# A token's two expert rows summed by an accumulating load on GpSimd's queue instead of a GpSimd addition

**Profiler page.** The page is one execution under the profiler, slowest core; times in us unless marked ns, Lnnn a source line. Parts: engine busy times, 40 slices in busy tenths (PEclk is TensorE's granted clock), DMA queues, the critical chain, the costliest instruction groups (busy, mean ns, idle before and its releaser), DMA issues.

```text
span 400.2 us, 8791 instructions
## 1 busy us (share of the span) xinstructions
PE 373.9 (93%) x2646; PEld 340.0 (85%) x2647; DVE 270.2 (68%) x760; ACT 226.6 (57%) x471; POOL 223.7 (56%) x258
## 2 busy tenths in 40 slices
PE   2999999999999999998999979999999999999951
PEld 2889888898989888896878869999999999978851
DVE  4667597878878787675878734555565555524896
ACT  4863866659393847637373315667766677552210
POOL 4102415766576675756576400666766677762990
PEclk9999999999999999999999979999999999999986
DMA  8998341533507072956664757876555665366996
GB/s 268 386 288 255 146 183 56 223 122 129 216 27 292 23 290 94 401 217 237 211 227 141 233 132 221 268 230 186 167 184 168 192 187 173 110 242 251 413 406 271
DMA packets 43898, 84.72 MB, mean 212 GB/s; under 512 B 6617, under 2 KB 30814, under 8 KB 42336
## 3 DMA queue, kind: packets, MB, share of 16 engines
q1 hardware_dynamic: 36384, 66.94, 49.4%
q0 software_dynamic: 6912, 16.93, 11.4%
q10 hardware_dynamic: 576, 0.53, 0.4%
HBM read 46.06 MB, written 40.40 MB: 216 GB/s over the span
## 4 chain that ended last, share of the span: by engine, by line
PE 76%; DVE 7%; DMA 6%; issue 4%; POOL 4%; ACT 2%; SPq 1%; DVEq 0%; POOLq 0%; ACTq 0%
PE bank L1180 62%; PE bank L1405 4%; PE bank L1288 3%; PE bank L1187 3%; PE bank L1429 2%; POOL rows_by_expert L553 2%; DMA cx<-rows_by_expert 2%; DVE res_middle L1133 2%; DMA wv<-in_L_attn_Wv 1%; DMA y<-y_by_token 1%; POOL y_by_token L585 1%; DMA rows_by_expert<-xn,slot 1%; DVE res_early L1133 1%; DVE xn L945 1%; PE bank L1230 1%
## 5 line engine op out<-in xcount | busy, mean ns | idle before, releaser
L585 POOL DMA_INDIRECT y_by_token<-cy,dest x80 | 78.9, 986 | 57.4 <-ACT cy L788 30.8
L553 POOL DMA_INDIRECT rows_by_expert<-xn,slot x64 | 63.0, 985 | 21.6 <-issue 20.6
L618 ACT ACTIVATE xn<-x,shift,rstd 128x256 f32<-128x256 f32 (+1 forms) x64 | 33.2, 590 | 40.6 <-POOL shift L541 40.6
L1180 PE MATMUL bank<-we_hi,cxT_hi 128*128 x160 | 47.8, 299 | 1.3 <-DVE cxT_lo L820 1.3
L1180 PE MATMUL bank<-we_hi,cxT_lo 128*128 x160 | 46.0, 287 | 0.0
L1180 PE MATMUL bank<-we_lo,cxT_hi 128*128 x160 | 45.9, 287 | 0.0
L533 POOL TENSOR_SCALAR var_eps<-mean_var 128x4 f32<-128x4 f32 x16 | 3.8, 236 | 61.7 <-DVE mean_var L840 61.4
L1180 PE MATMUL bank<-v_hi,pT_hi 128*128 128x256 f32 x128 | 36.9, 288 | 0.0
L1180 PE MATMUL bank<-v_lo,pT_hi 128*128 128x256 f32 x128 | 36.1, 282 | 0.0
L1180 PE MATMUL bank<-v_hi,pT_lo 128*128 128x256 f32 x128 | 36.1, 282 | 0.0
L788 ACT ACTIVATE cy<-bank,gate 128x256 f32<-128x256 f32 x80 | 31.4, 475 | 6.0 <-PE bank L1180 3.5
(11 more groups left out here) (229 smaller groups left out, 1211.5 us busy)
## 6 DMA issues: line engine op xcount, KB each, us to landing
cx<-rows_by_expert SPq DMA_DIRECT2D x80, 130.0 KB
y<-y_by_token SPq DMA_DIRECT2D x16, 512.0 KB, 9.7
we_hi_dram<-we_hi_part SPq DMA_DIRECT2D x7, 768.0 KB, 3.9
x<-in_L_attn_x SPq DMA_DIRECT2D x8, 512.0 KB, 7.9
x_dram<-x SPq DMA_DIRECT2D x8, 512.0 KB, 3.2
x2T_dram<-x2T_a SPq DMA_DIRECT2D x3, 1024.0 KB
we_hi<-we_hi_dram SPq DMA_DIRECT2D x1, 3072.0 KB, 11.6
we_raw<-in_L_ffn_Wg SPq DMA_DIRECT2D x16, 128.0 KB, 3.4
```

The costliest lines, as they stand in the source:

```text
L553: g.indirect_dma_start(rows_by_expert, bass.IndirectOffsetOnAxis(ap=slot[par][:, c:c + 1], axis=0), xn2[par][:, c % NT, :], None).then_inc ...
L585: g.indirect_dma_start(y_by_token, bass.IndirectOffsetOnAxis(ap=dest[m][:, s:s + 1], axis=0), cy[m % 2][:, s, :], None, bounds_check=2 * T ...
L618: last = a.activation(dst[:, j, 0:D], src, ACT.Identity, bias=shift[k][:, j:j + 1], scale=rstd[k][:, j:j + 1])
L1180: last = t_.matmul(dst, l, r, start=(n == 0), stop=(n == 3 * len(terms) - 1))
```

**Starting point.**

- median of 3 runs: 402.43 us (402.14 to 405.6)
- the profiled execution's own time: 402.35 us
- its span: 400.2 us
- TensorE / VectorE / ScalarE / GpSimd busy: 373.9 / 270.2 / 226.6 / 223.7 us
- last indirect store of expert rows issued: 361.87 us
- 16 loads of expert rows issued: from 364.52 us, over 7.63 us
- one indirect store of 128 rows, GpSimd's time (L585, x80): 986 ns
- the 7 final stores of batches 0 to 6 issued: 373.19 to 395.54 us
- one final store of 512 KB from `res_early`, issue to landing: 7.4 us (median)

**Task.**

```python
x = x + att(layernorm(x))            # softmax(q k^T) * norm @ v
h = layernorm(x).reshape(4096, 256)
shared = silu(h @ Sg) * (h @ Su) @ Sd
topk_p, topk_i = top_k(softmax(h @ Wr), 2)
routed = sum over the token's two experts e:  p_e * (silu(h @ Wg[e]) * (h @ Wu[e]) @ Wd[e])
out = x + routed + shared
```

**Patch.** The best row of batches 0 to 6 is no longer loaded into `y[1]` by SyncE and added by GpSimd. When the second row has landed in `y[0]`, GpSimd issues a DMA that loads the best row and adds it into `y[0]`. Each batch has its own semaphore for that. Batch 7 is as before, except for the order in which loads are issued.

```diff
             def load_y(b):
-                for k, rows in enumerate([y_second, y_best]):
-                    sp.dma_start(y[k][:, b, :, :].rearrange("p j d -> p (j d)"), rows[ORDER[b]])\
-                        .then_inc(S["y_last" if b == B - 1 and k == 1 else f"y_in{b}"], 16)
+                sp.dma_start(y[0][:, b, :, :].rearrange("p j d -> p (j d)"), y_second[ORDER[b]])\
+                    .then_inc(S[f"y_in{b}"], 16)
+                if b == B - 1:
+                    sp.dma_start(y[1][:, b, :, :].rearrange("p j d -> p (j d)"), y_best[ORDER[b]])\
+                        .then_inc(S["y_last"], 16)
...
             for b in range(B - 1):
-                pool.wait_ge(S[f"y_in{b}"], 32)
-                rows = [y[k][:, b, :, :].rearrange("p j d -> p (j d)") for k in range(K)]
-                g.tensor_tensor(rows[0], rows[0], rows[1], ALU.add).then_inc(S["y_summed"], 1)
+                hold(f"y_in{b}", 16)
+                g.dma_start(y[0][:, b, :, :].rearrange("p j d -> p (j d)"), y_best[ORDER[b]], accum_op=ALU.add)\
+                    .then_inc(S[f"y_sum{b}"], 16)
...
             def add_experts(b):
-                dve.wait_ge(S["y_summed"], b + 1)
+                dve.wait_ge(S[f"y_sum{b}"], 16)
```

More of the change, by code:

```diff
@@ L264, in block_kernel @@
             res_in0 res_in1 res_in2 res_in3 res_in4 res_in5 res_in6 res_in7
-            y_in0 y_in1 y_in2 y_in3 y_in4 y_in5 y_in6 y_in7 y_last y_added y_summed last_added out_done""".split()
+            y_in0 y_in1 y_in2 y_in3 y_in4 y_in5 y_in6 y_in7 y_last y_added y_sum0 y_sum1 y_sum2 y_sum3 y_sum4 y_sum5 y_sum6 last_added out_done""".split()
         S = {n: sem(n) for n in names}
```

**Estimate beforehand.** The prediction took the DMA engines, full in the last stretch, to set the end: 402.4 + 6.5 = 409 us, 8 times in 10 between 400 and 420.

**Outcome.** Change in run time: +1.8%.

| | before | after |
|---|---|---|
| median in the same set | 402.8 us (4 runs) | 410.62 us (409.48 to 411.69, 4 runs) |
| ratio | | 1.0179, 95% interval 1.0143 to 1.0216 |
| the profiled execution's own time, its span | 402.35, 400.2 us | 409.48, 407.1 us |
| TensorE / VectorE / ScalarE / GpSimd busy | 373.9 / 270.2 / 226.6 / 223.7 us | 373.3 / 264.3 / 225.9 / 209.3 us |
| last indirect store of expert rows issued | 361.87 us | 361.75 us |

The kernel became slower by 1.8%, and the interval lies clear of 1 (the quotient of the two medians would be 1.0194). The two traces issue the first load of expert rows within 0.02 us of each other; the whole 6.9 us of span were lost behind it, in a stretch of 35.7 us before and 42.6 us after.

What follows compares the result with a forecast made beforehand.

Steps and rivals of the forecast that it cites:

- The DMA term: Last stretch: seven accumulating loads cost 9.0 us more DMA work; room after 390 us takes 2.5, leaving about 6.5 us.
- The condition set for it: The 9.0 us of extra DMA work holds if the engines' time goes by what they read, old row and new.
- VectorE's additions: Three disturbed additions ahead of the last shared products shrink from 8.86 to 3.69 us, gaining 5.2 us on the path.
- the late start: First expert sum needs a second transfer after a landed load: 2 to 4 us later than 371.94 us, eating most gain.
- TensorE's delay by stalled sums: Sums that VectorE waits for inside its order delay TensorE's last products too; no size given.
- The rival: Accumulating load moves at a plain load's rate, DMA work unchanged: about 400 us; no chance of its own given.

**Why the prediction was right, and where it was off.**

The prediction gave 409 us, slower by over 1% with a chance of 0.62; measured were 410.62 us, a ratio of 1.0179 (1.0143 to 1.0216).

- **Main cause.** The seven loads that add the best row into the second row on their way cost the DMA engines about twice what plain loads of the same 512 KB do, in a stretch where the engines were nearly full already. Alone on the engines they move 207 GB/s of counted bytes where plain loads move 416. In the changed kernel they take 18.4 us of all 16 engines, 2.63 us each, beside 1.38 us for a plain transfer. With the addition alone taken off these loads, all waits and queues kept, the kernel took 403.38 us, against 403.43 us for the kernel before (ratio 1.0005, 0.9975 to 1.0035): within that interval the whole loss is the price of adding on the way.
- **The DMA term** was forecast as 7 x 1.28 = 9.0 us more work, less 2.5 us of room at the end, so +6.5 us. Measured: 10.1 us more work (31.8 to 41.9 us from the first load on), less 3.2 us of room, so +6.9 us of span. Work and room were both set too low, and that the two errors nearly cancel is luck. The condition set for it, that the engines' time goes by what they read, fits the factor of two, but a second read was not seen. The Trainium skill ("Collectives: The Full Stack", section "The bandwidth ceiling: the fold count and why AG ≠ RS ≠ AR") says of ReduceScatter, the adding collective, that the add needs two source reads, and gives a measured ratio of 1.93 between the copying collective's rate and its own; the trace agrees with that ratio: 416 / 207 = 2.0 alone, 2.63 / 1.38 = 1.9 in the kernel.
- **VectorE's additions** of the expert sums were to shrink to 1.23 us with no GpSimd addition beside them, three of them from 8.86 to 3.69 us in all, 5.2 us on the path to the end. They did, all seven: 1.21 to 1.23 us instead of up to 3.43 us. (The forecast took 1.23 us, as the time alone, from the addition at 371.94 us, though by the records GpSimd's second addition began beside it at 372.07 us; the changed kernel confirms the figure.) But the 5.2 us do not reach the end. In the kernel before without GpSimd's additions VectorE finished 6.0 us earlier in the last stretch, and the time fell by 0.4% (ratio 0.9937 to 0.9987). The DMA engines, full there until some 3.5 us before the end, took the rest back. The prediction put the gain on the path and then let the late start eat most of it; the runs show that full DMA engines would have kept most of it anyway.
- **The late start** of the first sum, which needs two loads in a row, was forecast as 2 to 4 us and is the step that was mis-sized: VectorE took the sum up 6.1 us later than before (378.01 against 371.94 us). With the addition taken off the second load it was still 4.4 us later, counted from the first load's issue, so that much came from two loads in a row on shared engines; the other 1.7 us came with the addition, which that term left out. The miss does not show in the total, as the sum set the late start against the gain in VectorE's additions and went by DMA alone.
- **TensorE's delay by stalled sums** was named as a further cost. The stalls are there (VectorE waits 7.7, 2.1 and 2.0 us, TensorE's last product ends near 398 instead of 392 us), but they cost nothing at the end: in the changed kernel with all sums added behind the shared expert, the shared expert's last addition came 12 us earlier and the kernel took 411.13 us.
- **The rival**, an accumulating load at a plain load's rate, was given about 400 us. What it would have made is shown by the run with the addition taken off: no difference from before. It counted on VectorE's 5.2 us less 2 to 3 us of late start; the late start alone was 4.4 us there.

**What to carry to other kernels.**

Before handing an engine's work to the DMA, look at the DMA share of that very stretch: with the DMA engines full, what the busy engine gives up comes back as transfer time. Price an accumulating load as two plain ones, whatever the bytes in the records say; that is measured here for loads of 512 KB in fp32 from HBM, and no other size or type was tried. A faster VectorE is worth what the transfers let through; here 6.0 us of its time were worth 0.4%.

**What the runs showed of the hardware.**

Seven accumulating loads leave as many packets and bytes in the records as seven plain ones (1008 and 3.67 MB), so their price shows only in share and rate: full engines at 278 GB/s beside a plain queue, at 207 alone, where plain transfers fill them at 404 to 416. A GB/s figure below that of other full stretches is a sign to look for.

The two queues share an engine by packets and not by time. In the changed kernel from 380 to 398 us, by queue (packets, MB, share of the engines):

```profile
q0 software_dynamic: 678, 2.45, 68.1%
q1 hardware_dynamic: 679, 2.52, 37.0%
```

678 packets went against 679, while the accumulating ones took nearly twice the time; in each 4 us from 380 to 400 us the two counts also lie within 5 of each other, of some 150 each. Plain transfers beside the accumulating loads land later as well: the slowest of SyncE's eight loads of second rows took 16.4 us from issue to landing, and 13.3 us with the addition taken off GpSimd's loads. (Landing times go by what else is queued too: a store from `res_early` took 10.0 us in the changed kernel, but 11.5 us in the kernel before without GpSimd's additions, where all loads are plain.) The Trainium skill ("DMA: Bandwidth & Descriptors", section "SWDGE vs HWDGE vs iDMA") says that an engine goes round robin between its queues; the equal packets agree.

A plain load on GpSimd's queue costs the engines as much as a transfer on SyncE's (1.34 us, against 1.35 us as the mean of nine loads and eight stores, for 512 KB each). Its issue takes GpSimd 0.54 us, that of an accumulating one 0.86 us in the changed kernel (medians); with seven accumulating loads issued one right behind the other it took 0.99 to 2.88 us each.
